# Last attention stage: pairs of transposed scores, and a new order of TensorE's work around them

### What does this kernel compute?

```
x = rmsnorm(hidden_states, ln_w)
q = (x @ wq.T)            -> 32 heads of 16
k = (context @ wk.T)      -> 8 key heads of 16, each used by 4 query heads
v = (context @ wv.T)      -> 8 value heads of 16
scores = q @ k.T / sqrt(16);  attn = softmax(scores);  out = (attn @ v) @ wo.T
```

### What does the change do?

Edits, all in this stage's block:

- `scores_t` takes a pair of units. Its six products alternate between the two units, that is between two strips of 32 rows and two banks: high parts of both, low parts of both, maxima of both. It waits once, for both exponentials of the pair before.
- `keys_and_values` is split into `keys` and `values`, with a semaphore each. ACT takes the keys' high part when the keys alone are done; DVE's copy of the values is a function of its own and stands behind the first `maxima`.
- `output` takes a range of its four products and is called in two halves.
- PE's order in a step is new. The two halves of `queries`, `keys`, `values`, the two halves of `weighted_values` and of `output` now stand between the short groups. `weighted_values(b, s, 1)` is the last of the step, behind `maxima_as_rows(n)`.
- ACT's and DVE's orders follow: exponentials come in pairs, `updated(b - 1)` stands behind `maxima_spread(n)`.

No product, copy or transfer is added or removed; semaphore waits are.

TensorE's functions and its step:

```diff
-                def scores_t(b, s, n):
-                    g = ORDER[n]
-                    c, r = g // RG, slice(32 * (g % RG), 32 * (g % RG) + 32)
-                    if n == 0:
+                def scores_t(b, s, pair):
+                    units = []
+                    for n in (2 * pair, 2 * pair + 1):
+                        g = ORDER[n]
+                        units.append((n, g // RG, slice(32 * (g % RG), 32 * (g % RG) + 32)))
+                    if pair == 0:
                         after(pe, s_nmb, b + 1)
-                    if n >= 2:
-                        after(pe, s_pt, b * KV3 + (n - 1))
-                    at = slice(c * QG * P, (c + 1) * QG * P)
-                    keys = k4[r, s, c * P:(c + 1) * P]
-                    nc.tensor.matmul(pst[:, n % 2, :], keys, qhi[r, s, at], start=True, stop=False,
-                                     skip_group_check=True)
-                    nc.tensor.matmul(pst[:, n % 2, :], keys, qlo[r, s, at], start=False, stop=False,
-                                     skip_group_check=True)
-                    nc.tensor.matmul(pst[:, n % 2, :], sel2[r, c, :], nmb[r, :, :].rearrange("p i t -> p (i t)"),
-                                     start=False, stop=True, skip_group_check=True).then_inc(s_st, 1)
+                    else:
+                        after(pe, s_pt, b * KV3 + 2 * pair)
+                    for part in (qhi, qlo):
+                        for n, c, r in units:
+                            nc.tensor.matmul(pst[:, n % 2, :], k4[r, s, c * P:(c + 1) * P],
+                                             part[r, s, c * QG * P:(c + 1) * QG * P], start=(part is qhi), stop=False,
+                                             skip_group_check=True)
+                    for n, c, r in units:
+                        nc.tensor.matmul(pst[:, n % 2, :], sel2[r, c, :], nmb[r, :, :].rearrange("p i t -> p (i t)"),
+                                         start=False, stop=True, skip_group_check=True).then_inc(s_st, 1)
...
-                def output(b, after_weights=True):
-                    after(pe, s_o, b + 2)
-                    if after_weights:
-                        after(pe, s_ws, b * 4 + 8)
-                    for i in range(QG):
+                def output(b, heads, after_weights=True):
+                    if heads[0] == 0:
+                        after(pe, s_o, b + 2)
+                        if after_weights:
+                            after(pe, s_ws, b * 4 + 8)
+                    for i in heads:
...
                 def step(b, s, before=True, last=False):
                     n = b + 1
                     scores_t(b, s, 0)
                     if not last:
                         queries(n, range(0, 4))
+                    weights_transposed(b, 0, first=not before)
                     scores_t(b, s, 1)
                     if not last:
                         queries(n, range(4, 8))
-                    scores_t(b, s, 2)
-                    if not last:
-                        keys_and_values(n)
-                    scores_t(b, s, 3)
-                    weights_transposed(b, 0, first=not before)
-                    scores_t(b, s, 4)
                     weights_transposed(b, 1)
                     if not last:
+                        keys(n)
+                    weights_transposed(b, 2)
+                    scores_t(b, s, 2)
+                    weights_transposed(b, 3)
+                    if not last:
                         scores(n, 1 - s, 0)
-                    scores_t(b, s, 5)
-                    weights_transposed(b, 2)
+                        values(n)
+                    weighted_values(b, s, 0)
                     if not last:
                         scores(n, 1 - s, 1)
-                    scores_t(b, s, 6)
-                    weights_transposed(b, 3)
-                    scores_t(b, s, 7)
+                    scores_t(b, s, 3)
                     if not last:
                         scores(n, 1 - s, 2)
                     if before:
-                        output(b - 1)
-                    weighted_values(b, s, 0)
-                    weighted_values(b, s, 1)
+                        output(b - 1, range(0, 2))
                     if not last:
                         scores(n, 1 - s, 3)
+                    if before:
+                        output(b - 1, range(2, 4))
+                    if not last:
                         maxima_as_rows(n)
+                    weighted_values(b, s, 1)
```

ScalarE's step:

```diff
                     exponentials(b, 0)
                     exponentials(b, 1)
+                    weights_stored(b, 0)
+                    exponentials(b, 2)
+                    exponentials(b, 3)
                     if not last:
                         queries(b + 1, 1 - s)
-                    exponentials(b, 2)
+                    weights_stored(b, 1)
                     if not last:
                         keys(b + 1)
-                    exponentials(b, 3)
-                    weights_stored(b, 0)
+                    weights_stored(b, 2)
                     exponentials(b, 4)
-                    weights_stored(b, 1)
                     exponentials(b, 5)
-                    weights_stored(b, 2)
+                    weights_stored(b, 3)
                     exponentials(b, 6)
-                    weights_stored(b, 3)
                     exponentials(b, 7)
```

VectorE's step:

```diff
                     front(n, 1 - s)
-                    for unit in range(3):
+                    maxima(n, 0)
+                    values(n, 1 - s)
+                    for unit in range(1, 4):
                         maxima(n, unit)
+                    maxima_spread(n)
                     if before:
                         updated(b - 1)
-                    maxima(n, 3)
-                    maxima_spread(n)
                     back(b)
```

More of the change, by code:

```diff
@@ L2114, in l3_attention @@
         s_qp = sem("q_projected")
-        s_kv = sem("k_and_v_projected")
+        s_kp = sem("k_projected")
+        s_vp = sem("v_projected")
         s_qhi = sem("q_hi_ready")
@@ L2151, in _ @@
                 pe.sem_inc(s_pv, 1)
-                pe.sem_inc(s_kv, 1)
                 cb = lambda b: lambda k: chip.ctx_t[:, k, bass.ds(b * P, P)]
@@ L2164, in queries, with keys, values @@
                         mm.then_inc(s_qp, 1)
-                def keys_and_values(b):
+                def keys(b):
                     for c in range(NC):
                         for k in range(KT):
-                            nc.tensor.matmul(pk[:, c * P:(c + 1) * P], wk[:, k, c * P:(c + 1) * P], cb(b)(k),
-                                             start=(k == 0), stop=(k == KT - 1))
+                            mm = nc.tensor.matmul(pk[:, c * P:(c + 1) * P], wk[:, k, c * P:(c + 1) * P], cb(b)(k),
+                                                  start=(k == 0), stop=(k == KT - 1))
+                    mm.then_inc(s_kp, 1)
+                def values(b):
                     after(pe, s_cs, b + 1)
@@ L2173, in keys_and_values @@
                         mm = nc.tensor.matmul(pv_, cs[:, k, :], wv[:, k, :], start=(k == 0), stop=(k == KT - 1))
-                    mm.then_inc(s_kv, 1)
+                    mm.then_inc(s_vp, 1)
                 def scores(b, s, unit):
@@ L2225, in weighted_values @@
                         mm.then_inc(s_pv, 1)
-                def output(b, after_weights=True):
-                    after(pe, s_o, b + 2)
-                    if after_weights:
-                        after(pe, s_ws, b * 4 + 8)
-                    for i in range(QG):
+                def output(b, heads, after_weights=True):
[4 more added lines that the diff above has]
+                    for i in heads:
                         mm = nc.tensor.matmul(py[:, :], ot[:, i * P:(i + 1) * P], wo[:, i, :], start=(i == 0),
                                               stop=(i == QG - 1))
-                    mm.then_inc(s_y, 1)
+                    if heads[-1] == QG - 1:
+                        mm.then_inc(s_y, 1)
                 pw = py[:, :].bitcast(BF16)
@@ L2290, in step @@
                     if before:
-                        output(b - 1)
-                    weighted_values(b, s, 0)
-                    weighted_values(b, s, 1)
+                        output(b - 1, range(0, 2))
                     if not last:
                         scores(n, 1 - s, 3)
+                    if before:
+                        output(b - 1, range(2, 4))
+                    if not last:
                         maxima_as_rows(n)
+                    weighted_values(b, s, 1)
                 queries(0, range(0, 8))
-                keys_and_values(0)
-                for unit in range(4):
+                keys(0)
+                scores(0, 0, 0)
+                values(0)
+                for unit in range(1, 4):
                     scores(0, 0, unit)
@@ L2307, in _ @@
                 step(NB - 1, 1, last=True)
-                output(NB - 1, after_weights=False)
```

(19 more changed lines are left out.)

### What did one profiled run look like?

The page is one execution under the profiler, slowest core; times in us unless marked ns, Lnnn a source line. Parts: engine busy times, 40 slices in busy tenths (PEclk is TensorE's granted clock), DMA queues, the critical chain, the costliest instruction groups (busy, mean ns, idle before and its releaser), DMA issues. The chain is left out here.

```text
span 1820.7 us, 26629 instructions
## 1 busy us (share of the span) xinstructions
PE 1511.1 (83%) x8875; PEld 918.7 (50%) x8875; DVE 1011.8 (56%) x1644; ACT 358.7 (20%) x705; POOL 67.0 (4%) x92
## 2 busy tenths in 40 slices
PE   1799759999999867979999999987779899974554
PEld 0576623444444355657777777754364555521221
DVE  2666568887741173235666666653423423337886
ACT  0333321111131031011121121111013222211121
POOL 3000020000000000000000000001400000000000
PEclk9899859999999978989999999978878778776777
DMA  5000011111000080000000000003000000000000
GB/s 192 1 0 0 1 35 35 36 35 34 13 1 0 19 203 27 0 10 21 25 20 24 21 19 23 21 14 98 1 1 1 1 0 0 0 0 6 12 12 18
DMA packets 52310, 44.55 MB, mean 24 GB/s; under 512 B 38497, under 2 KB 38689, under 8 KB 51362
## 3 DMA queue, kind: packets, MB, share of 16 engines
q1 hardware_dynamic: 52258, 43.85, 8.0%
HBM read 41.74 MB, written 2.10 MB: 24 GB/s over the span
## 5 line engine op out<-in xcount | busy, mean ns | idle before, releaser
L924 DVE TENSOR_SCALAR f_side<-f_chunk 128x1536 f16<-128x1536 f32 x165 | 148.0, 953 | 45.7 <-PE f_sum L768 44.4
L768 PE MATMUL f_sum<-f_side,f_diag 128*128 128x512 f16 x495 | 121.7, 388 | 8.9 <-DVE f_side L924 7.3
L768 PEld LDWEIGHTS f_sum<-f_side,f_diag 128*128 128x128 f16 x495 | 47.7, 99 | 91.1 <-issue 43.4
L1565 PE MATMUL a_ps_b<-h_all,weights_a 128*128 (+1 forms) x768 | 92.0, 279 | 1.3 <-PEq L124 1.3
L1565 PEld LDWEIGHTS a_ps_b<-h_all,weights_a 128*128 128x128 f32 x768 | 89.0, 195 | 5.9 <-issue 5.9
L1653 PE MATMUL a_ps_y<-weights_a,a_o_t 128*128 128x512 f32 x192 | 89.2, 612 | 2.7 <-DVE a_v_ones L1785 2.0
L787 PE MATMUL f_gate<-h_all,f_w_t 128*128 128x512 f32 (+1 forms) x176 | 87.4, 597 | 0.0
L787 PE MATMUL f_up<-h_all,f_w_t 128*128 128x512 f32 (+1 forms) x176 | 79.6, 592 | 0.0
L2160 PEld LDWEIGHTS a_ps_a<-h_all,weights_a 128*128 128x128 f32 x512 | 72.7, 231 | 11.0 <-issue 11.0
L2160 PE MATMUL a_ps_a<-h_all,weights_a 128*128 (+1 forms) x512 | 75.5, 318 | 2.6 <-DVE a_sel L2396 2.6
L839 PE MATMUL f_sum<-weights_a 128*128 128x512 f32 (+1 forms) x176 | 75.7, 592 | 0.0
(11 more groups left out here) (316 smaller groups left out, 2776.6 us busy)
## 6 DMA issues: line engine op xcount, KB each, us to landing
f_chunk<-in_l_w SPq DMA_DIRECT2D x30, 256.0 KB, 3.0
weights_a<-in_l_wgu SPq DMA_DIRECT2D x16, 232.0 KB
weights_a<-in_l_wq SPq DMA_DIRECT2D x48, 64.0 KB, 2.4
weights_a<-in_l_wo SPq DMA_DIRECT2D x1, 3072.0 KB, 11.7
weights_a<-in_l_wd SPq DMA_DIRECT2D x16, 192.0 KB, 3.1
x_res<-in_x SPq DMA_DIRECT2D x1, 2048.0 KB, 8.2
ctx_nat<-in_ctx SPq DMA_DIRECT2D x1, 2048.0 KB, 13.3
ctx_tr<-in_ctx_tr SPq DMA_DIRECT2D x4, 512.0 KB, 13.4
```

The lines of the kernel that those rows point to most:

```text
L768: mm = nc.tensor.matmul(psum[:, j, :], diag[:, k, :], side[:, k % RING, j * D:(j + 1) * D], start=(k == 0), stop=(k == LEVELS - 1), skip_g ...
L924: nc.vector.tensor_scalar(side[:, k % RING, :], wch[:, u, :], bounds[k], steps[k][0], ALU.is_le if k < ZERO else ALU.is_gt, ALU.mult).then ...
L1565: mm = nc.tensor.matmul(pb[:, u % 2, g * P:(g + 1) * P], wq_of(k, u, g), h_t[:, k, bass.ds(b * P, P)], start=(k == 0), stop=(k == KT - 1))
```

### How fast was the old version?

| | us |
|---|---|
| median of 3 runs | 1824.54 (1823.87 to 1826.28) |
| the profiled execution | 1822.57 |
| its span, first to last instruction | 1820.7 |
| mean granted TensorE clock over the span | 0.885 of full speed |
| this stage's block, first query product to last update of x | about 1327.5 to 1634.0 of the span |

### What happened to the run time?

The edit saved 4.4% of the run time.

The changed kernel took 1746.0 us (median of 4 runs, 1743.4 to 1747.7) against 1825.4 (1823.9 to 1827.2): a ratio of 0.956, 95% interval 0.955 to 0.958. The prediction was 1747.

The account below looks back on a forecast made before the run. TensorE, at half speed for much of each step, was taken as the bound. Savings of 69.9, 2.5 and 4 took 1822.6 us to 1746.2; with the median 2.0 above the profiled execution, 1747 was predicted, range 1732 to 1760.

Parts of the forecast that it names:

- Long products, 17.6: Full step: queries, keys, values, weighted values and output on TensorE at full clock sum to 17.6 us.
- Pairs at 0.75: Transposed scores: two units side by side cost 0.75 us per pair, bounds 0.75 to 1.5; four pairs 3.0.
- the double row: Old trace, start of last step: two products merged into one 0.61 us row, taken as showing units run side by side.
- Transposes, 1.7: Full step: about 23 weight transposes priced at 1.7 us, from 8 taking 0.58.
- Waits, 0.35 and 0.85: Full step: TensorE waits 0.35 us for ScalarE's copy of the third piece, 0.85 at the third scores for the second maxima.
- The other covers: Full step: other waits hidden behind long products, including the maxima's spread, 1.3 us per step if uncovered.
- The clock high through all full steps: Stretches without a long product, 2.2 us at longest, were taken as too short for TensorE's clock to fall.
- 3.7: Old kernel, end of step 0: a gap of 3.7 us, 1.41 busy, through which the clock stayed at 1.00.
- The sum: Whole kernel: steps 1 to 6 save 69.9 us, step 0 2.5, last step 4; in all 76.4.
- Rival 1: Full steps: the clock still falls once or twice in each, 1771 or 1795 us; chance 0.20.
- Rival 2: Pairs run one behind the other, 0.75 more each, 20 us in all, 1767 us; chance 0.06.
- Rivals 3 and 4: Full steps: clock stays low, 1887 us, chance 0.04; or no change, another engine setting the step, chance 0.02.

Follow-up runs that it names:

- e2: Changed kernel with both units of each pair on the same 32 rows of the array, nothing else different: 1762.8 us, ratio 0.967.
- e1: Changed kernel with a pair's six products written unit by unit instead of alternating: 1746.2 us, ratio 0.957.
- e4: Changed kernel reordered: query halves ahead of the first two pairs, half the weighted values between third pair and fourth transposed piece: 1737.0 us, ratio 0.954.
- e7: Changed kernel with the last half of the weighted values moved ahead of the transposed maxima: 1752.9 us, ratio 0.963.
- e6: Changed kernel with output, weighted values, fourth scores and maxima at the step's end in the old order: 1769.4 us, ratio 0.971.
- e5: Kernel before, with only its transposed-score units put in adjacent pairs and the rest of the order kept: 1792.0 us, ratio 0.985.
- e3: Kernel before, plus two unread products per step around the transposed maxima, where TensorE idles: 1806.9 us, ratio 0.991.
- e8: Kernel of e4 plus unread products ahead of and in the first step and ahead of the last output: 1729.0 us, ratio 0.950.

### Why was the prediction right, and where it was not?

The total was off by 1 us; its terms were not all that good.

- *Long products, 17.6.* Measured 17.7: queries 7.36, keys 1.85, values 1.09, weighted values 3.71, output 3.70. Right.
- *Pairs at 0.75.* Right (0.75), and e2 shows what the other end would have been (1.39). The bound taken was the one that the double row pointed to. e1 shows why that row was a sound witness: its units were not written in alternation either.
- *Transposes, 1.7.* Mis-sized. The four pieces take 0.50, 0.19, 0.85 and 0.96 (the last with 0.21 of idle time in it), together 2.5. The price per transpose came from the first piece. In step 0 of the same run the third piece took 0.43, from its start to the next group's, as the prediction had it; in the loop it takes 0.85. The fourth piece, though, takes 0.38 in the loop of e4 (the last two rows):

```profile
1360.10 0.50 PE L2265 MATMUL a_ps_y<-ident,ctx_nat 128*128 128x128 bf16 x6
...
1360.53 0.39 PE L2212 MATMUL a_ps_st<-a_q_hi,a_k_split 32*128 32x512 f16 x2
...
1435.80 0.45 PE L2265 MATMUL a_ps_y<-ident,ctx_nat 128*128 128x128 bf16 x5
1436.18 0.40 PE L2190 MATMUL a_ps_a<-a_k_split,a_q_hi 32*128 32x128 f16 x8
```

  The loop's steps take their addresses from registers and step 0 does not. That alone is not the cause, since the fourth piece of e4 is in the loop too; there half of the weighted values stands ahead of it. What stands ahead of a piece thus matters as well. Why, no run shows.
- *Waits, 0.35 and 0.85.* The second, for VectorE's maxima, is right (0.88). The first has about the size (0.19, and 0.21 behind the piece) but not the cause: ScalarE's copy of the third piece ended at 1439.22, 0.3 us before the fourth piece began, and the profile puts both gaps down to issue. The wait for ScalarE was covered whole. The other covers held; e7 puts the last one at 1.1, priced at 1.3.
- *The clock high through all full steps.* Half right. It was high in four of six in this execution, and fell once, for 3.4 us, in steps 4 and 5, which took 27.4 and 27.5 in place of 25.8. Both falls came as `values` began, right behind the stretch from `keys`, put at 2.2 us; with the slow transposes it measures 3.1 (1437.68 to 1440.83). But 3.1 is below 3.7 too, so what failed is the measure: the prediction compared lengths. It took a stretch that holds a fall at its whole length, 4.6 us, where the clock fell 2.6 us into it. The same stretch of 3.1 us held in four steps here and in all six of e1 and of e7. That the clock fell in only two steps does not follow from the argument and is in part luck. In e4 a long product stands in the stretch, and the clock held throughout.
- *The sum.* A full step at 25.0 was 0.9 short without a fall, 0.8 of it by the transposes, and 1.4 short on average: steps 1 to 6 saved 62.7, not 69.9. Step 0 and what stands ahead of it saved 5.2 where 2.5 was said, the last step 4.3 where 4 was said, and 3.3 came from elsewhere, which no term had. The errors cancelled, and that is luck. The last figure does not follow from the sum either: 1746.2 and the 2.0 named beside it make 1748.2, not 1747.
- *Rival 1*, a fall in each step, did not come; a fall in two of the six did. Each lasted 3.4 us and cost 1.6, where 4 was said; of the two rows behind that price, given as 5 to 6 us, one is 4.7 (1453.1 to 1457.8). *Rival 2* is the e2 kernel, at 1763 for 1767 said. *Rivals 3 and 4*: the clock is 0.98 over six steps, and no other engine is near 26 us of work.
- By the Trainium skill (TensorE: Matmul & The Clock Gate, "A second HAM failure mode: psum-queue depth-cycling"), cycling through PSUM banks left short idle gaps between groups in another kernel, often enough to swing the clock. In e4 four pairs per step go through two banks, and in six steps there are 0.9 us of idle time at a clock of 1.00: the cycling left no such gaps there. By the same page of the Trainium skill ("Part 4: PE-mode transpose"), transposes do not count as busy for the clock in the same way. That is neither shown nor excluded: both falls came right behind the stretch that has two pieces of them, and e1 and e7, with the same stretch, had none.

What stays open is what decides a fall exactly. The same step end of about 4 us lost the clock in the kernel before, and in e6 it held twice and lost it twice.

### What carries over to other kernels?

Where a profile shows two levels of TensorE's clock, price the work at both and look at what stands between the long products: here some 43 of 63 us came from the clock. The order moved it (e2, e4), pairs alone did in part (e5), and so did products that nobody reads (e3). Put long products into the places where TensorE would wait for another engine; they cover the wait and keep the clock in one. Products on different row strips and in different banks ran side by side as soon as they were written next to each other (e1), and on one strip, in two banks, they did not (e2). So small ones belong together, on different strips, and not spread among large ones. No run tried one bank.

### What did the runs show of the hardware that was not expected?

- TensorE starts products of different row strips out of their written order (e1: second unit's high part at 1457.34, together with the first unit's, ahead of the first unit's low part at 1457.57).
- Work that nobody needs can make a kernel faster: 15 us in e3, and about 8 us from e4 to e8.
- A clock fall of 3.4 us cost about 1.6 us of a full step (25.8 against 27.4; 28.7 against 30.4 in e6). In the kernel before, two falls per step kept the clock low for 16.5 of 37.7 us.
